# Shared experts of a two-layer MoE tower: down products as three f16 products instead of one f32 product

**Profile.** The page is one execution under the profiler, slowest core; times in us unless marked ns, Lnnn a source line. Parts: engine busy times, 40 slices in busy tenths (PEclk is TensorE's granted clock), DMA queues, the critical chain, the costliest instruction groups (busy, mean ns, idle before and its releaser), DMA issues.

```text
span 962.8 us, 20426 instructions
## 1 busy us (share of the span) xinstructions
PE 734.6 (76%) x7632; PEld 626.7 (65%) x7632; DVE 525.5 (55%) x1150; ACT 329.4 (34%) x664; POOL 150.8 (16%) x140
## 2 busy tenths in 40 slices
PE   4873378787688869999999858999965039999930
PEld 2663366676545659999975647888855039999920
DVE  2537767777653445455533466777755225555512
ACT  1221344444311224444521124555432124554400
POOL 2338000000006900000017000000000620000044
PEclk9897577888569979999999968999975569999975
DMA  6673000000203138888832000000000358888712
GB/s 160 204 233 82 1 1 1 0 0 0 74 1 104 49 99 237 243 221 233 232 119 63 4 1 1 2 2 2 2 1 1 98 147 235 242 246 245 196 52 71
DMA packets 43952, 94.00 MB, mean 98 GB/s; under 512 B 8115, under 2 KB 20931, under 8 KB 43898
## 3 DMA queue, kind: packets, MB, share of 16 engines
q1 hardware_dynamic: 38138, 80.23, 30.2%
q0 software_dynamic: 5760, 13.02, 4.3%
HBM read 80.33 MB, written 12.88 MB: 97 GB/s over the span
## 4 chain that ended last, share of the span: by engine, by line
PE 58%; DVE 19%; DMA 6%; issue 6%; ACT 4%; POOL 4%; SPq 1%; DVEq 0%; ACTq 0%; POOLq 0%
PE ps L891 14%; PE ps L347 8%; PE ps L350 7%; PE ps L356 6%; PE ps L601 5%; PE ps L843 4%; DMA big<-w 2%; PE ps L739 2%; DVE big L1245 2%; POOL slots L546 2%; DMA shared<-xcol 2%; POOL big L557 2%; PE ps L584 2%; PE ps L706 2%; DVE mx L1291 2%
## 5 line engine op out<-in xcount | busy, mean ns | idle before, releaser
L891 PE MATMUL ps<-wd,hb 128*96 128x192 f32 (+1 forms) x768 | 132.3, 329 | 1.5 <-ACT ysb L1094 1.5
L891 PEld LDWEIGHTS ps<-wd,hb 128*96 128x96 f32 (+1 forms) x768 | 117.5, 157 | 10.7 <-issue 4.4
L1205 DVE SCALAR_TENSOR_TENSOR shared<-wraw,shared 128x768 f16<-128x768 f32 x99 | 101.1, 1022 | 24.8 <-ACT shared L956 24.1
L546 POOL DMA_INDIRECT slots<-xn,slot_i x44 | 43.3, 985 | 431.8 <-DVE slot_i L1455 419.0
L557 POOL DMA_INDIRECT big<-slots,slot_i x44 | 44.2, 1004 | 320.9 <-SPq L478 308.1
L956 ACT ACTIVATE shared<-wraw 128x768 f16<-128x768 f32 x99 | 82.9, 839 | 21.0 <-DMA wraw<-e_wa 20.3
L1540 DVE SCALAR_TENSOR_TENSOR hb<-ps,silu 128x384 f32<-128x384 f32 (+1 forms) x96 | 49.8, 519 | 57.6 <-ACT silu L1088 57.6
L347 PE MATMUL ps<-xgh,shared 128*128 128x192 f16 (+1 forms) x384 | 78.0, 246 | 2.2 <-DVE shared L1205 2.2
L350 PE MATMUL ps<-xgh,shared 128*128 128x192 f16 (+1 forms) x384 | 77.7, 246 | 0.0
L1088 ACT ACTIVATE silu<-ps 128x384 f32<-128x384 f32 (+1 forms) x96 | 44.1, 461 | 69.2 <-PE ps L358 68.8
L993 ACT ACTIVATE work<-work 108x432 f32<-108x432 f32 (+1 forms) x55 | 34.9, 635 | 82.9 <-DVE work L1298 82.7
(11 more groups left out here) (239 smaller groups left out, 2104.1 us busy)
## 6 DMA issues: line engine op xcount, KB each, us to landing
wraw<-e_wa SPq DMA_DIRECT2D x64, 288.0 KB, 3.7
wd<-e_wd SPq DMA_DIRECT2D x32, 576.0 KB, 5.9
wraw<-e_wa SPq DMA_DIRECT2D x64, 192.0 KB, 3.8
wraw<-e_wa SPq DMA_DIRECT2D x64, 96.0 KB, 3.4
shared<-xcol SPq DMA_DIRECT2D x11, 408.4 KB
slots<-zero POOLq DMA_DIRECT2D x7, 576.0 KB, 5.5
big<-w SPq DMA_DIRECT2D x4, 907.5 KB
xg<-slots SPq DMA_DIRECT2D x16, 144.0 KB, 5.2
```

The source lines that it names most:

```text
L546: nc.gpsimd.indirect_dma_start(out=slots_dram, out_offset=bass.IndirectOffsetOnAxis(ap=slot_i[:rows, k, t:t + 1], axis=0), in_=xn[:rows, t ...
L891: mm = nc.tensor.matmul(ps[:BT[l], 7, j * D:(j + 1) * D], hb[:, s, o:o + BT[l]], wd[:, s, q, :], start=q == 0, stop=q == HC - 1)
L1205: nc.vector.scalar_tensor_tensor(out=wal[s][:, p, :], in0=wraw[:, p, :], scalar=W_SCALE, in1=wah[s][:, p, :], op0=ALU.mult, op1=ALU.subtra ...
```

**Old kernel.**

| what | before |
|---|---|
| median of 3 runs | 961.46 us |
| the profiled execution: its time / its span | 964.63 us / 962.8 us |
| granted TensorE clock, mean | 0.852 |
| PE busy | 734.6 us (76%) |
| DVE busy | 525.5 us (55%) |
| ACT busy | 329.4 us (34%) |
| POOL busy | 150.8 us (16%) |
| down products of the shared experts, L843 PE, 264 records | 46.6 us |

**Reference program.**

```python
def _L0_ffn_ref(hidden_states, gate_w, shared_wg, shared_wu, shared_wd, wg, wu, wd):
    ...
    g = jnp.einsum('nh,shi->sni', x, shared_wg)
    u = jnp.einsum('nh,shi->sni', x, shared_wu)
    shared_out = jnp.einsum('sni,sih->snh', jax.nn.silu(g) * u, shared_wd).mean(axis=0)
    ...                                  # routed_out: top 2 of 16 experts per token
    return (shared_out + routed_out).reshape(B, T, H)
```

**Modification.** The hidden values and the down weights are split into f16 high and low parts, and each down product becomes three f16 products (high by high, high by low, low by high; `product` is the existing helper). The weights are scaled by W_SCALE = 64 when split, and VectorE's final addition divides by it. ScalarE writes the high parts, VectorE the low parts. VectorE's product of silu and up now goes back into `silu` instead of `hsh`, so a `silu` buffer is free only when the low part has been taken from it. The split weights lie behind the four parts of the gate and up weights in `shared`.

```diff
-    hsh = big[:, 0:HC * 4 * G].rearrange("p (m t) -> p m t", m=HC)
+    hsh, hsl = (big[:, i * HC * 2 * G:(i + 1) * HC * 2 * G].bitcast(F16).rearrange("p (m t) -> p m t", m=HC)
+                for i in range(2))
+    o_wds = 4 * half
+    wdsh, wdsl = (shared[:, o_wds + i * HC * D // 2:o_wds + (i + 1) * HC * D // 2].bitcast(F16).rearrange(
+        "p (m n) -> p m n", m=HC) for i in range(2))
...
 # SyncE, load of the first routed down weights
-                        sp.wait_ge(m["dnp"], NT)
+                        sp.wait_ge(m["wdl"], 1)
...
 # TensorE
-                    pe.wait_ge(s_wd, 16 * (e + 1))
...
-                        pe.wait_ge(m["mul"], n)
+                        pe.wait_ge(m["low"], n)
+                        pe.wait_ge(m["wdl"], e + 1)
...
-                                mm = nc.tensor.matmul(ps[:G, 6 + ny % 2, 0:D], hsh[:, q, j * G:(j + 1) * G],
-                                                      wd[:, 0, q, :], start=q == 0, stop=q == HC - 1)
+                                mm = product(ps[:G, 6 + ny % 2, 0:D], [x[:, q, j * G:(j + 1) * G] for x in (hsh, hsl)],
+                                             (wdsh[:, q, :], wdsl[:, q, :]), q == 0, q == HC - 1)
...
 # ScalarE
+                def split_shared_down(e):
+                    act.wait_ge(s_wd, 16 * (e + 1))
+                    nc.scalar.mul(wdsh[:, :, :], wd[:, 0, :, :], W_SCALE).then_inc(m["wdh"], 1)
+
+                def take_hidden(e, gi, n):
+                    w = len(GROUPS[gi]) * G
+                    act.wait_ge(m["mul"], n + 1)
+                    if n % HC == 0 and gi:
+                        act.wait_ge(m["dnp"], NT * e + GROUPS[gi][0])
+                    nc.scalar.copy(hsh[:, n % HC, 0:w], silu[:, n % 2, 0:w]).then_inc(m["hid"], 1)
...
                             act.wait_ge(m["gup"], n + 1)
-                            if n % (3 * HC) >= 2:
-                                act.wait_ge(m["mul"], n - 1)
+                            if n >= 2:
+                                act.wait_ge(m["low"], n - 1)
                             nc.scalar.activation(silu[:, n % 2, 0:w], ps[:, 2 * (n % 3), 0:w], ACT.Silu, scale=XW
                                                  ).then_inc(m["silu"], 1)
+                            if q:
+                                take_hidden(e, gi, n - 1)
+                            if q == 1 and gi == 0:
+                                split_shared_down(e)
                             n += 1
+                        take_hidden(e, gi, n - 1)
...
 # VectorE
+                def split_shared_down(e):
+                    dve.wait_ge(m["wdh"], e + 1)
+                    nc.vector.scalar_tensor_tensor(out=wdsl[:, :, :], in0=wd[:, 0, :, :], scalar=W_SCALE,
+                                                   in1=wdsh[:, :, :], op0=ALU.mult, op1=ALU.subtract
+                                                   ).then_inc(m["wdl"], 1)
+
+                def low_part(gi, n):
+                    w = len(GROUPS[gi]) * G
+                    dve.wait_ge(m["hid"], n + 1)
+                    nc.vector.tensor_tensor(hsl[:, n % HC, 0:w], silu[:, n % 2, 0:w], hsh[:, n % HC, 0:w],
+                                            ALU.subtract).then_inc(m["low"], 1)
...
                             dve.wait_ge(m["silu"], n + 1)
-                            if q == 0 and gi:
-                                dve.wait_ge(m["dnp"], ny)
-                            nc.vector.scalar_tensor_tensor(out=hsh[:, q, 0:w], in0=ps[:, 2 * (n % 3) + 1, 0:w],
+                            nc.vector.scalar_tensor_tensor(out=silu[:, n % 2, 0:w], in0=ps[:, 2 * (n % 3) + 1, 0:w],
                                                            scalar=XW, in1=silu[:, n % 2, 0:w], op0=ALU.mult,
                                                            op1=ALU.mult).then_inc(m["mul"], 1)
                             n += 1
+                            if q:
+                                low_part(gi, n - 2)
                             if 1 <= n <= len(stages):
                                 stages[n - 1](l)
+                            if n % (3 * HC) == len(stages) + 1:
+                                split_shared_down(e)
+                        low_part(gi, n - 1)
...
-                            nc.vector.scalar_tensor_tensor(out=h[:, t, :], in0=ps[:G, 6 + ny % 2, 0:D], scalar=0.5,
+                            nc.vector.scalar_tensor_tensor(out=h[:, t, :], in0=ps[:G, 6 + ny % 2, 0:D], scalar=0.5 / W_SCALE,
```

More of the change, by code:

```diff
@@ L259, in program @@
     m_names = ("lgp", "oh", "cnt", "ex", "exr", "idx", "scat", "comb", "ydone")
-    M = [{n: sem(f"m{l}_{n}") for n in m_names + (() if l else ("gup", "silu", "mul", "dnp", "dne"))}
+    M = [{n: sem(f"m{l}_{n}") for n in m_names + (() if l else ("gup", "silu", "mul", "hid", "low", "wdh", "wdl", "dnp", "dne"))}
          for l in range(2)]
@@ L1052, in experts @@
                 nc.scalar.activation(pw[:, 1, :], pw[:, 1, :], ACT.Exp).then_inc(m["exr"], 1)
+                def split_shared_down(e):
[7 more added lines that the diff above has]
+                    nc.scalar.copy(hsh[:, n % HC, 0:w], silu[:, n % 2, 0:w]).then_inc(m["hid"], 1)
                 def shared_expert(e):
                     n = 3 * HC * e
-                    for tiles in GROUPS:
+                    for gi, tiles in enumerate(GROUPS):
                         w = len(tiles) * G
```

**Effect.** Run time went up by 2.5%.

The changed kernel takes 986.9 us (median of four runs, 984.96 to 990.21), against 963.9 us for the kernel before in the same comparison. The ratio is 1.0248, 95% interval 1.0169 to 1.0328: 2.5% slower, about 23 us.

A forecast was written before the change was run, and what follows sets the result against it. It took the kernel as bound by TensorE in turn with a short serial chain. About 22 us added, less 11.4, plus about 1.5 gave +12 us, with some 2 us more for GpSimd: 975 us, 8 in 10 within 964 to 986.

The forecast's parts named there:

- The added wait: Shared experts, copy and subtraction ahead of the down products: these start 3.4 us later for four tiles, 2.9 us for three.
- +5 us for VectorE's extra work: First expert's first group, where VectorE is already the limit: six subtractions and the weight split add about 5 us.
- 1.5 for the combine: Second expert: where its combine holds up a burst, about 1.5 us is added.
- The saving of 11.4 us on the path: Shared experts' down products: f16 instead of f32 saves 2.1 us for four tiles, 11.4 us for all 22 tiles.
- Some 2 us for VectorE's subtraction meeting GpSimd: First expert's last group: the subtraction in SBUF meets GpSimd's L517 and L521, for some 2 us more.
- The ending on the other side: Copies and subtractions hide behind gate and up work: 955 us, not slower; within 1% 0.24, faster by over 1% 0.06.

**Why the prediction was wrong: the saving on TensorE was taken at a clock that the added wait itself took away.**

I forecast slower, +12 us and some 2 us more, 975 us with a range of 964 to 986. The direction was right; the time was 986.9 us, just above the range, and the loss was 23 us where 14 were forecast.

- **The added wait: right in its mechanism and near in size.** The prediction said that copy and subtraction lie between the product with up and the down products, that two silu buffers stretch the last chunks from 0.6 to 1.8 us each, and that a group of four tiles starts its down products 3.4 us later. The trace has 1.78 us a chunk, and in the first expert's second group 15.68 us from the end of the first down products to the start of the next instead of 11.85: +3.8 us. In the first group, where I had put +5 us for VectorE's extra work, it is +4.0 us, and VectorE's busy time in that stretch rose from 18.5 to 23.0 us. In the second expert the waits grew by 4.7, 3.8 and 1.7 us, 10.2 in all; forecast were 4.2, 3.4 and 2.9 us and 1.5 for the combine, 12 in all. So the waits came out no longer than forecast, and the miss lies elsewhere. With four silu buffers instead of two the kernel took 971.7 us, 1.3% slower than before instead of 2.5%, so the two buffers are a cause that is shown.
- **The saving of 11.4 us on the path: this step failed, and it is the main miss.** It priced a product at 0.25 us per three, read where the clock was 1.00 and PE was never idle, and took off 2.1 us for every four tiles. In the changed kernel all down products together kept PE busy for 46.7 us, before for 46.6: nothing was saved. The four groups of four tiles took 8.05, 8.13, 8.81 and 8.26 us, 33.3 us, where before they took 32.2 us: +1.0 us instead of the -8.3 us that 16 of the 22 tiles were to give. The last group of the second expert took 7.44 us, before 6.12. The price itself was right where the clock was full: with the products alone, without copy and subtraction, three of the four groups took 6.14 to 6.16 us for 72 products, and the kernel took 948.5 us, 1.2% faster than before. What was wrong was to add the terms as if they were independent. PE is idle 3.7 to 5.9 us ahead of each set of down products, TensorE's clock goes down to 1.2 GHz, and the first 3.0 to 5.8 us of each set run at half speed. In the first expert's first group the saving was lost even without an added wait: with the products alone its 72 took 7.80 us, at a mean granted clock of 0.78, where the f32 products of before had 1.00.
- **That the clock is the cause is shown,** by filling the wait with 24 products of no use, in every group but the very first: in the first expert's second group the wait was as long, the clock stayed at 1.00, the 72 down products took 6.14 us instead of 8.13, and the kernel took 972.1 us, 1.3% slower than before instead of 2.5%. All down products together then kept PE busy for 37.6 us instead of 46.7. The weight load is ruled out as the cause: with 128 columns of weights a load took 98 ns instead of 128, and the kernel was 2.4% slower than before all the same. A rule stands behind the clock: the page "TensorE: Matmul & The Clock Gate" of the Trainium skill, section "What's actually happening", says that the default state is throttled and that activity releases it. The trace agrees: 1.00 before the wait, 0.50 from 320.46 to 324.50 us, and 1.00 again under load.
- **Some 2 us for VectorE's subtraction meeting GpSimd: not borne out.** The meeting did happen: one subtraction of 0.5 us took 6.67 us, from 333.12 us on, while GpSimd's subtraction ran from 332.71 to 339.43 us. The page "SBUF — State Buffer" of the Trainium skill, section "Who interferes with whom", tells of a port pair that VectorE and GpSimd share and that one of them holds for its whole instruction; the two operations end within 0.4 us of each other here, as that has it. But before the change VectorE's weight split paid as much, three pieces in 9.39 us. (The prediction read there that two GpSimd operations ran meanwhile. The longer one had ended at 328.60 us, before the split began at 331.42; the split met the subtraction, 331.82 to 339.13 us.) With GpSimd's operation cut into six pieces both kernels gained about half a per cent, and the 2.5% between them stayed.
- **The ending on the other side** was that copies and subtractions hide, 955 us. They didn't hide. Leaving them out gave 948.5 us; the 955 us had 5 us more in it for VectorE's work in the first group, so its size was fair.

The main cause of the outcome is then: the split of the hidden values delays the down products of the groups by some 4 us (1.7 to 4.7 where the trace shows it by itself), through two silu buffers and one more round between ScalarE and VectorE; and these waits leave TensorE's clock at 1.2 GHz for the first part of the down products, which eats the 11 us that the f16 products were to save (PE busy 46.7 us in them, with the waits filled 37.6). What stays open: with four buffers and a filled wait the kernel is still 1.1% slower than before (970.4 us, 1.0084 to 1.0145), 2.3 points above the products alone. In the trace of that kernel 5 us of it lie in the first expert's first group, where VectorE also does the routing and the wait isn't filled (45.1 us against 40.1 up to the end of its down products); the rest of the two experts is within 0.6 us of before. The remaining part of the loss isn't placed, and no run divided it among the copies, the subtractions and the weight split.

**What to carry to other kernels.**

When a change makes products cheaper but puts a wait ahead of them, price the products at the clock that PE has after that wait: look in the profile for stretches where PE was idle about as long and read the granted clock behind them. They give a hint and no more, as the first two points of the next section show. A run with the wait filled by useless products then settles it: if the time falls, the clock was the price. And before splitting an operand through a small ring of buffers, count what now has to end before a buffer is free: here one more copy and one more subtraction tripled the step between the last chunks of a group, from 0.6 to 1.78 us.

**What the runs showed of the hardware.**

- TensorE's granted clock fell to 1.2 GHz within an idle stretch of about 3.5 us (four silu buffers: 1.00 until 313.00 us, 0.54 on average to 314.45) as it did within one of about 5 us, and held through stretches of 1.4 us. In between the length of the idle stretch didn't decide: in the kernel before, PE was idle 2.9 us ahead of the very first down products and had 1.00 for all of them; with the products alone it was idle 1.9 us at the same place, and the clock fell 0.9 us into the products, to 0.51 from 289.30 to 292.75 us.
- A shorter idle stretch didn't give a cheaper restart. With four buffers 72 down products took 8.77 and 8.80 us behind 3.5 us of idling; behind 5.0 us they took 8.13 and 8.26 in the changed kernel and 7.77 and 7.73 with 128 columns of weights; without a loss of clock they took 6.14.
- f16 weight loads of 128 columns took 98 ns and of 108 columns 128 ns at the full clock, yet the products with 192 columns followed each other every 82 ns with either: the load was hidden.
- A VectorE operation with two inputs in SBUF waited for all of a GpSimd subtraction of 3456 columns (6.67 us for 0.5). One with an input in PSUM took its usual 0.5 us inside such a subtraction (with four buffers from 328.94 us, GpSimd's ran from 328.75 to 335.60 us).
